# w1 loaded behind the first unit of x, later fills, and another count of gathers ahead

## The chip, the cores and the metric

One Trainium2 chip, one core. The metric is device time in microseconds, the median of three runs of the whole kernel.

## The reference

39 embedding tables of width D = 16 are gathered by ids for B = 1024 examples into x0 (1024, 39, 16). Three layers of a compressed interaction network follow, each with H = 128 outputs, and their sums over D go, with 16 dense features, through a small network:

```python
def cin_layer(X0, Xi, W, b):
    Wr = W.reshape(H, F0, Fi)
    return jnp.einsum('hjk,bjd,bkd->bhd', Wr, X0, Xi) + b[None, :, None]
...
for W, b in Ws:
    Xi = cin_layer(X0, Xi, W, b)
    res.append(Xi.sum(axis=2))
z = jnp.concatenate(res, axis=1)
h = jnp.concatenate([z, dense_ctx], axis=1)
h = relu(h @ W_top1 + b_top1); h = relu(h @ W_top2 + b_top2)
y = h @ W_top3
```

## The kernel before

The batch is cut into 8 tiles of 128 examples, a tile into 16 groups of 8 examples (8 x 16 = 128 columns (example, d)), four groups to a quarter. There are 32 quarters in the run, numbered 0 to 31 here; groups are numbered through, 0 to 127, as are the products of the groups. Quarters 0 and 1 are fetched as two half-size units each (units 0 to 3), every later quarter as one unit.

**How x comes in.** POOL gathers rows of the tables by indirect DMA (`gather`, L474 and L481): 5 gathers for each of units 0 to 3 (numbers 0 to 19), 10 for each later quarter (20 to 29 for quarter 2, 30 to 39 for quarter 3, and so on to 319). The text counts them from 1: gather 40 completes quarter 3. When all gathers of a unit have landed, SP writes them to DRAM in another order (`turned`, three DMAs, L334; of unit 0 ACT issues two), reads x_f back (L340) and, for quarters 1 and later, reads 18 pieces into `x_lay`, which has two halves for even and odd quarters (`fetch`, `lay_out`, L349). Quarter 0's x_lay is filled by TensorE instead: `first_fill` spreads x_f by matmuls with 0/1 matrices (L845, six fills in two halves, one half for each unit), and ACT and VectorE copy the results (`first_copy`, L357).

**What is computed for a group.** VectorE forms the products of field pairs (`products`, L696: z from x_lay). TensorE does layer 0 for a pair of groups (L857), ACT and VectorE split the result into a high and a low part (L521, L717). Layer 1 is 39 blocks of matmuls in three passes (w_hi x_hi, w_lo x_hi, w_hi x_lo; L866), in chunks of four blocks: five chunks go to ACT, which scales them (L540) and has POOL add them up (four adds, L490, `parts<-scaled` is the first), five to VectorE, which multiplies and adds them onto POOL's sum (`multiply_add`, L734) and reduces the four partial sums (`x2_sum`, L742). Layer 2 is one matmul G per group (L898), 39 matmuls per tile (L909) and the top network of the tile, all put between the chunks of the next tile's groups 2 to 5.

**What sets the order.** Every engine has a program written out by hand; the engines meet at semaphores alone. Group i on POOL: it waits for `s_x2` of group i - 2 (L496), does four adds, and issues `GATHERS[i]` gathers between them (L503). VectorE's turn i handles the chunks of group i - 1: multiply-add 0 (it waits for POOL's last add of group i - 1, L728), the products of group i + 4 (L754), the multiply-adds 1 to 4, the reduction. In the first four turns the products stand where `PRODUCTS_FIRST` (behind multiply-add 0) and `PRODUCTS_LATER` (at the end of the turn) put them. `products` waits for the 18 reads of its quarter (L691). TensorE's program for group i has five chunks of group i for ACT and five chunks of group i - 1 for VectorE (`ORDER`), with layer 0 of the next pair at `L0_PLACES`. A chunk for VectorE waits until its bank (one of three) is free (L886).

Gathers are issued ahead of all groups up to `AHEAD` (L130), and then by `GATHERS` (L131):

```python
AHEAD = 24
GATHERS = [3, 3] + [3, 2] * (TILES * GPT // 2 - 1)
```

**The start.** SP loads the first ids, the constants (identity, mask, biases, the 0/1 matrices `spread`), w0 in two halves, and the rest of the ids (L377 to L386). ACT issues the load of w1 (2.5 MB in four pieces, L650) as soon as the first ids are there, and casts it to w1_hi (`w1_high`, L644). VectorE makes w1_lo in 20 pieces (`w1_low`, L775). TensorE does plain matmuls on the identity until x_f is there (L1023, four behind each of the gathers 4 to 10, after all constants), the six fills, ten plain matmuls (L1029), layer 0 of pair 0, the transposes that give x_bd (L836), and then the groups. At the end eight plain matmuls (L1046) stand ahead of the last G (L1047).

Of the kernel before, what the change touches and what calls it, by code (L numbers as in the profile page):

```python
# [31 lines left out]
TILES = B // P  # L32
# [20 lines left out]
TURNS = 3  # L53
# [27 lines left out]
def make_units():  # L81

    units, first, b0, offset = [], 0, 0, 0
    while b0 < B:
# [21 lines left out]
LAST_AC, LAST_DC = 7, 3  # L106
LAST_ORDER = [("act", 0), ("act", 1), ("dve", 0), ("act", 2), ("dve", 1), ("act", 3), ("dve", 2), ("act", 4),
              ("dve", 3), ("act", 5), ("dve", 4), ("act", 6)]
WARM_LAST = 8
SLOTS = 5  # L110
STEPS = F - AC * JC
POOL_STEPS = AC - 1
# [6 lines left out]

L0_PLACES = [(0, 4), (0, 5), (0, 6), (0, 8), (0, 9), (1, 0), (1, 1)]  # L120
FILLS = NA + NB
PRODUCTS_FIRST = {1: 4, 3: 7}
PRODUCTS_LATER = {1: 5, 2: 6}
X_BD_PLACES = [13, 1, 6, 9]

W1_LOADS = 4
W1_PIECES = 20
W1_EARLY, W1_MIDDLE = 5, 10
WARM_FROM, WARM_TO, WARM_STEP, WARM_MORE = 4, 11, 4, 10
AHEAD = 24  # L130
GATHERS = [3, 3] + [3, 2] * (TILES * GPT // 2 - 1)  # L131

F32 = mybir.dt.float32
F32R = mybir.dt.float32r
# [33 lines left out]
def dve_j(t, i, m):  # L168

    first = JC * (act_chunks(t, i) + m)  # L170
    return range(first, min(first + JC, F))
# [17 lines left out]
def dlrm_cin_kernel(nc, tables, ids, bases, dense_t, w0a, w0b, b0, w1_t, b1, w2_t, b2,  # L189
                    wt1, bt1, wt2, bt2, wt3, identity, spreads, row_mask, turned, out):  # L190
    ctx = ExitStack()
    with ctx:
# [6 lines left out]
        def sem(name):  # L199
            return ctx.enter_context(nc.semaphore(name))  # L200
# [58 lines left out]

        last_h1_banks = [y_act[0], y_act[1], cin0_bank, y_dve[2]]  # L260
        last_h2_banks = [g_ps, y_dve[0]]
        first_banks = [y_dve[2], y_dve[0], y_dve[1], g_ps, y_act[1], y_act[0]]

        s_ids = sem("ids_loaded")
        s_ids_first = sem("first_ids_loaded")
# [5 lines left out]
        s_w1 = [sem(f"w1_loaded{n}") for n in range(W1_LOADS)]  # L271
        s_w0 = sem("w0_loaded")
        s_w2 = sem("w2_loaded")
        s_const = sem("consts_loaded")
        s_dense = sem("dense_loaded")
        s_top = sem("top_loaded")
# [94 lines left out]
        def _(sp):  # L371
            def load_ids(gs, loaded):

                sp.dma_start(ids_sb[:, gs], ids[:, gs]).then_inc(loaded, 16)
                sp.dma_start(bases_sb[:, gs], bases[:, gs]).then_inc(loaded, 16)

            load_ids(slice(0, FIRST_GATHERS), s_ids_first)  # L377
            sp.dma_start(ident[:, :], identity).then_inc(s_const, 16)
            sp.dma_start(mask[:, :], row_mask).then_inc(s_const, 16)
            sp.dma_start(b0_sb[:, :], b0).then_inc(s_const, 16)  # L380
            sp.dma_start(b2_sb[:, :], b2).then_inc(s_const, 16)
# [1 line left out]
            sp.dma_start(spread, spreads).then_inc(s_const, 16)  # L383
            sp.dma_start(w0_two[:, 0], w0a).then_inc(s_w0, 16)
            sp.dma_start(w0_two[:, 1], w0b).then_inc(s_w0, 16)
            load_ids(slice(FIRST_GATHERS, ALL_GATHERS), s_ids)  # L386

            def fetch_first(unit):

                sp.wait_ge(s_gather_first[unit], 16 * UNITS[unit].gathers)  # L390
                for which in range(1 if unit == 0 else TURNS):
                    write_turned(sp, unit, which)
                sp.wait_ge(s_turned, 16 * TURNS * (unit + 1))
                read_x_f(sp, unit, WRAP if unit < UPQ else F, s_xf_first[unit])
                if unit >= UPQ:
                    read_lays(sp, unit, s_lay_first[unit - UPQ])
# [65 lines left out]

            for unit in range(FIRST_UNITS):
                fetch_first(unit)
            sp.wait_ge(s_diag0, 2)
            load_diagonal(0, 0)
            tiles(sp, body)
# [47 lines left out]
        def _(act):  # L515
# [123 lines left out]
            def w1_high(n):  # L639

                js = w1_js(n, W1_LOADS)
                cols = slice(js.start * H, js.stop * H)
                act.wait_ge(s_w1[n], 16)
                nc.scalar.copy(w1_hi[:, cols], w1_raw[:, cols]).then_inc(s_w1hi, 1)  # L644

            act.wait_ge(s_ids_first, 32)
            for n in range(W1_LOADS):
                js = w1_js(n, W1_LOADS)
                cols = slice(js.start * H, js.stop * H)
                act.dma_start(w1_raw[:, cols], w1_t[:, cols]).then_inc(s_w1[n], 16)  # L650
            w1_high(0)
            act.wait_ge(s_gather_first[0], 16 * UNITS[0].gathers)
            for which in (1, 2):
                write_turned(act, 0, which)
            w1_high(1)
            for m in (0, 2):
                act.wait_ge(s_spread, m + 1)
                first_copy(nc.scalar.copy, m, s_first_act)
            w1_high(2)
            w1_high(3)  # L660
            for m in (3, 5):
                act.wait_ge(s_spread, m + 1)
                first_copy(nc.scalar.copy, m, s_first_act)
            act.wait_ge(s_const, 16 * 6)
            x1_high(0, 0)
            x_bd_copy(0, 0)
            act.wait_ge(s_w0sum, 1)
            act.wait_ge(s_bias, 2)
            tiles(act, body)
# [10 lines left out]
        def _(dve):  # L680
            def products(t, i):

                q = i // QG

                if t == 0 and q == 0:
                    dve.wait_ge(s_first_act, 2 + i // PAIR * 2)
                    dve.wait_ge(s_first_dve, 1 + i // PAIR)
                elif t == 0 and q == 1:
                    dve.wait_ge(s_lay_first[i // PAIR - UPQ], 16 * LAYOUTS)
                else:  # L690
                    wait(dve, s_lay[q % 2], t, 16 * LAYOUTS * QUARTERS // 2, 16 * LAYOUTS * (q // 2))  # L691
                wait(dve, s_cin0, t, PPT, i // PAIR - 1)
                cols = slice(i % QG * P, (i % QG + 1) * P)
                lay = x_lay[0:KR, q % 2, :, cols]
                to = z[0:KR, i // PAIR % 2, :, i % PAIR * P:(i % PAIR + 1) * P]
                nc.vector.tensor_tensor(to.rearrange("r (m n) c -> r m n c", m=NA),  # L696
                                        lay[:, 0:NA, :].unsqueeze(2).broadcast_to([KR, NA, NB, P]),
                                        lay[:, NA:NA + NB, :].unsqueeze(1).broadcast_to([KR, NA, NB, P]),
                                        ALU.mult).then_inc(s_z, 1)
# [45 lines left out]
            def body(t, first, last):  # L745
                for i in range(GPT):
                    before = (t, i - 1) if i > 0 else None if first else (t - 1, GPT - 1)
                    if before:
                        multiply_add(*before, 0)
                    if first and i < ZLEAD:  # L750
                        if i in PRODUCTS_FIRST:
                            products(t, PRODUCTS_FIRST[i])
                    elif not (last and i + ZLEAD >= GPT):
                        products(t, i + ZLEAD)  # L754
                    if before:
                        multiply_add(*before, 1)
                    if i % PAIR == PAIR - 1 and not (last and i + 1 >= GPT):
                        x1_low(t, (i + 1) // PAIR)
                    if before:
                        multiply_add(*before, 2)  # L760
                    if i % PAIR == PAIR - 1 and not (last and i + 1 >= GPT):
                        res0_sum(t, (i + 1) // PAIR)
                    if before:
                        multiply_add(*before, 3)
                        multiply_add(*before, 4)
                        x2_sum(*before)
                    if first and i in PRODUCTS_LATER:
                        products(t, PRODUCTS_LATER[i])

# [8 lines left out]
            def add_bases(gs):  # L778

                nc.vector.tensor_tensor(rows[:, gs], ids_sb[:, gs], bases_sb[:, gs], ALU.add).then_inc(s_rows, 1)  # L780
# [3 lines left out]
            nc.vector.memset(wt1_dense[:, :], 0.0).then_inc(s_pad, 1)  # L784
            nc.vector.memset(dense[:, :], 0.0).then_inc(s_pad, 1)
            nc.vector.memset(x_diag[:, :, :, :, :], 0.0).then_inc(s_diag0, 1)
            dve.wait_ge(s_const, 16 * 6)
            dve.wait_ge(s_diag0, 1)
            nc.vector.tensor_copy(x_diag[:, :, :, :, F].rearrange("p s g b -> p (s g) b"),
                                  mask[:, :].unsqueeze(1).broadcast_to([P, 2 * QG, GB])).then_inc(s_diag0, 1)  # L790
# [1 line left out]
            nc.vector.tensor_scalar(b2_16[:, :], b2_sb[:, :], float(D), None, ALU.mult).then_inc(s_bias, 1)  # L792
            dve.wait_ge(s_w0, 32)
            nc.vector.tensor_tensor(w0[:, :, :], w0_two[:, 0], w0_two[:, 1], ALU.add).then_inc(s_w0sum, 1)
            for n in range(W1_EARLY):
                w1_low(n)
            dve.wait_ge(s_ids, 32)
            add_bases(slice(FIRST_GATHERS, ALL_GATHERS))
            dve.wait_ge(s_spread, 2)
            first_copy(nc.vector.tensor_copy, 1, s_first_dve)  # L800
            products(0, 0)
            products(0, 1)
            dve.wait_ge(s_spread, 5)
            first_copy(nc.vector.tensor_copy, 4, s_first_dve)
            for n in range(W1_EARLY, W1_MIDDLE):
                w1_low(n)
            x1_low(0, 0)
            res0_sum(0, 0)
            products(0, 2)
            products(0, 3)  # L810
            for n in range(W1_MIDDLE, W1_PIECES):
# [9 lines left out]
        def _(pe):  # L821
# [62 lines left out]
            def dve_chunk(t, i, m):  # L884

                wait(pe, s_steps, t, GPT * STEPS, dve_steps(DC * i + DVE_FREE[m]))  # L886
                if t == 0 and i == 0:
                    pe.wait_ge(s_w1lo, w1_pieces(dve_j(t, i, m)))
                three_passes(y_dve[DVE_BANK[m]], i, dve_j(t, i, m)).then_inc(s_ydve, 1)

# [124 lines left out]
                            if i == X_BD_PLACES[0] and not last:  # L1015
                                x_stage_two(t + 1, 0)

            pe.wait_ge(s_const, 16 * 6)

            for n in range(WARM_FROM, WARM_TO):  # L1020
                pe.wait_ge(s_issued, n)
                for k in range(WARM_STEP):
                    nc.tensor.matmul(y_dve[1][:, 0:P], ident[:, :], ident[:, :], start=True, stop=True)  # L1023
            for half in range(2):
                pe.wait_ge(s_xf_first[half], 16)
                for m in range(half * FILLS // 2, (half + 1) * FILLS // 2):
                    first_fill(m)
            for k in range(WARM_MORE):
                nc.tensor.matmul(misc[:, 0:P], ident[:, :], ident[:, :], start=True, stop=True)  # L1029
            pe.wait_ge(s_w0sum, 1)  # L1030
# [1 line left out]
                layer0(0, 0, k)  # L1032
            x_two_waits(0, 0)
            x_stage_two(0, 0)
            pe.wait_ge(s_first_act, 4)
            pe.wait_ge(s_first_dve, 2)
            tiles(pe, body)
            t, early = TILES - 1, N1 // P - 1
            for m in range(LAST_DC):
# [80 lines left out]
```

## Time and profile before

| | us |
|---|---|
| three runs | 1325.41, 1328.99, 1329.3 |
| median | 1328.99 |
| profiled execution | 1326.99 |
| its span | 1325.2 |
| granted TensorE clock, mean | 0.994 of full |
| TensorE busy | 1300.6 (98%) |
| VectorE busy | 1070.2 (81%) |
| POOL busy | 1053.8 (80%) |
| ACT busy | 859.0 (65%) |

The span is the time from the first to the last instruction of the profiled execution; the 1.8 us around it belong to the measured time. TensorE's busy time counts queued matmuls, so 98% says that it always has work, not that it runs at its peak. PEclk in the windows is the granted clock of TensorE as a share of full speed, 2.4 GHz; 0.50 is the lower level, 1.2 GHz. A row of the timeline merges like instructions that follow each other (x12 is twelve of them). A float32 matmul leaves two records.

### The profile page before, as it was taken

The page shows a single profiled execution, that of the slowest core. Times are in us where ns is not written, and L with a number is a line of the kernel's source. Part 1 is how long each engine was busy: PE and PEld are TensorE (multiplying, and loading weights), DVE is VectorE, ACT ScalarE, POOL GpSimd, SP SyncE. Part 2 cuts the span into 40 slices and gives each one's busy share as a digit, 9 for nine tenths or more (in the row PEclk, how much of TensorE's full clock was granted, in tenths as well). Part 3 has the DMA queues.
Part 4 walks back from the last instruction along what each step waited for, and adds up shares of the span by engine and source line. Part 5 has one row for each costly group of instructions (what it writes and reads, how often), then busy time and mean ns, then how long its engine had stood idle before and what let it go on. Part 6 is the DMA issues. An engine that isn't in the chain of part 4 may idle for free.

```text
span 1325.2 us, 22899 instructions
## 1 busy us (share of the span) xinstructions
PE 1300.6 (98%) x6276; PEld 1075.6 (81%) x6276; DVE 1070.2 (81%) x2839; ACT 859.0 (65%) x2881; POOL 1053.8 (80%) x838
## 2 busy tenths in 40 slices
PE   5899999999999999999999999999999999999998
PEld 4678888888888878878888788888888888888887
DVE  3598996899968998689977999778996889968983
ACT  2476775677756776577756777566775677756673
POOL 6699996789957998589976898778996789957662
PEclk8999999999999999999999999999999999999999
DMA  5225222022221112222211222202222022221000
GB/s 150 40 56 173 55 56 55 8 51 56 56 54 43 34 41 52 55 54 54 42 34 40 55 56 55 54 5 56 55 56 55 7 52 56 56 54 39 20 0 1
DMA packets 132773, 66.01 MB, mean 50 GB/s; under 512 B 101199, under 2 KB 109081, under 8 KB 132517
## 3 DMA queue, kind: packets, MB, share of 16 engines
q1 hardware_dynamic: 121301, 59.32, 17.6%
q0 software_dynamic: 10240, 2.64, 2.6%
q10 hardware_dynamic: 1104, 2.59, 0.6%
q8 instruction: 50, 0.82, 0.3%
q14 instruction: 78, 0.64, 0.2%
HBM read 57.78 MB, written 4.13 MB: 47 GB/s over the span
## 4 chain that ended last, share of the span: by engine, by line
PE 92%; DVE 3%; POOL 2%; issue 2%; DMA 1%; ACT 1%; POOLq 0%; SPq 0%; DVEq 0%; ACTq 0%
PE y_act L866 32%; PE y_dve L866 30%; PE cin L857 14%; PE misc L909 5%; PE g_ps L898 5%; DVE parts L734 2%; POOL parts L490 2%; PE misc L921 1%; PE misc L931 1%; PE misc L836 1%; POOL emb L481 1%; DMA emb<-in_tables,rows 1%; PE misc L923 0%; ACT scaled L540 0%; DVE z L696 0%
## 5 line engine op out<-in xcount | busy, mean ns | idle before, releaser
L540 ACT ACTIVATE scaled<-y_act,x_bd 128x128 f32<-128x128 f32 x2568 | 725.9, 372 | 406.1 <-PE y_act L866 388.3
L734 DVE SCALAR_TENSOR_TENSOR parts<-y_dve,x_bd,parts 128x128 f32<-128x128 f32 x2424 | 666.3, 339 | 204.0 <-PE y_dve L866 194.4
L490 POOL TENSOR_TENSOR parts<-parts,scaled 128x512 f32<-128x512 f32 x386 | 576.4, 1493 | 112.7 <-ACT scaled L540 92.3
L481 POOL DMA_INDIRECT emb<-in_tables,rows x320 | 309.8, 968 | 57.3 <-POOL parts L490 26.5
L866 PE MATMUL y_act<-w_hi,x_hi 128*128 128x512 f32 x642 | 324.7, 506 | 1.7 <-DVE x_lo L717 1.0
L866 PE MATMUL y_dve<-w_hi,x_hi 128*128 128x512 f32 x638 | 285.9, 448 | 4.3 <-DVE parts L734 4.0
L857 PE MATMUL cin<-z,w 117*128 117x256 f32 (+1 forms) x896 | 266.0, 379 | 0.2 <-DVE z L696 0.2
L866 PE MATMUL y_act<-w_hi,x_lo 128*128 128x512 f32 x642 | 253.5, 395 | 0.0
L866 PE MATMUL y_act<-w_lo,x_hi 128*128 128x512 f32 x642 | 252.2, 393 | 0.0
L866 PE MATMUL y_dve<-w_hi,x_lo 128*128 128x512 f32 x638 | 244.0, 382 | 0.0
L866 PE MATMUL y_dve<-w_lo,x_hi 128*128 128x512 f32 x638 | 243.3, 381 | 0.0
L490 POOL TENSOR_TENSOR parts<-scaled 128x512 f32<-128x512 f32 x128 | 167.5, 1308 | 78.2 <-issue 36.6
L696 DVE TENSOR_TENSOR z<-x_lay 117x1024 f32<-117x1024 f32 x128 | 209.8, 1640 | 1.6 <-ACT x_lay L357 1.6
L857 PEld LDWEIGHTS cin<-z,w 117*128 117x128 f32 (+1 forms) x896 | 168.9, 190 | 33.1 <-DVE z L696 0.7
L742 DVE TENSOR_REDUCE x<-parts 128x128 f32<-128x640 f32 x128 | 166.9, 1304 | 4.4
L866 PEld LDWEIGHTS y_dve<-w_hi,x_hi 128*128 128x128 f32 x638 | 120.2, 188 | 37.7 <-DVE parts L734 16.8
L866 PEld LDWEIGHTS y_act<-w_hi,x_hi 128*128 128x128 f32 x642 | 120.9, 188 | 35.0 <-ACT scaled L540 8.5
L866 PEld LDWEIGHTS y_act<-w_hi,x_lo 128*128 128x128 f32 x642 | 120.9, 188 | 27.1
L866 PEld LDWEIGHTS y_act<-w_lo,x_hi 128*128 128x128 f32 x642 | 121.9, 190 | 21.5
L866 PEld LDWEIGHTS y_dve<-w_lo,x_hi 128*128 128x128 f32 x638 | 120.8, 189 | 21.4
L866 PEld LDWEIGHTS y_dve<-w_hi,x_lo 128*128 128x128 f32 x638 | 120.0, 188 | 21.2
L529 ACT COPY g_sb<-g_ps 128x320 f32<-128x320 f32 x128 | 96.4, 753 | 6.3 <-PE g_ps L898 6.3
(79 smaller groups left out, 622.0 us busy)
## 6 DMA issues: line engine op xcount, KB each, us to landing
x_lay<-turned SPq DMA_DIRECT2D x540, 78.0 KB
emb<-in_tables,rows POOLq DMA_INDIRECT x320, 5.6
x_diag<-x_bd SPq DMA_DIRECT2D x256, 9.8 KB
w<-in_w_t SPq DMA_DIRECT2D x1, 2496.0 KB, 9.3
x_f<-turned SPq DMA_DIRECT2D x30, 78.0 KB
turned<-emb SPq DMA_DIRECT2D x30, 72.0 KB
g_sb<-in_w_t ACTq DMA_DIRECT2D x3, 640.0 KB, 11.0
turned<-emb SPq DMA_DIRECT2D x30, 48.0 KB
```

The lines of the kernel that those rows point to most:

```text
L481: nc.gpsimd.indirect_dma_start(out=emb[:, q % RING, n % GQ * D:(n % GQ + 1) * D], out_offset=None, in_=tables, in_offset=bass.IndirectOffs ...
L490: nc.gpsimd.tensor_tensor(out_, a, b, ALU.add).then_inc(s_pool, 1)
L529: nc.scalar.copy(g_sb[:, :, GB * i:GB * i + GB].rearrange("k j b -> k b j"), g_ps[:, 0:GB * FJ].rearrange("k (b j) -> k b j", b=GB)).then_ ...
L540: ins = nc.scalar.activation(to[:, k * H:(k + 1) * H], y_act[(AC * i + m) % ACT_BANKS][:, k * H:(k + 1) * H], ACT.Copy, scale=x_bd[:, i, j ...
L696: nc.vector.tensor_tensor(to.rearrange("r (m n) c -> r m n c", m=NA), lay[:, 0:NA, :].unsqueeze(2).broadcast_to([KR, NA, NB, P]), lay[:, N ...
L734: nc.vector.scalar_tensor_tensor(out=acc, in0=bank[:, k * H:(k + 1) * H], scalar=x_bd[:, i, j:j + 1], in1=acc, op0=ALU.mult, op1=ALU.add). ...
L742: nc.vector.tensor_reduce(x2[:, i % 2, :], parts[:, first:first + JC + 1, :].rearrange("p s h -> p h s"), AX_X, ALU.add).then_inc(s_x2, 1)
L836: ins = nc.tensor.transpose(misc[:, k * F:(k + 1) * F], x_f[0:F, GB * g:GB * g + GB, :], ident[0:F, 0:F])
L857: ins = nc.tensor.matmul(cin0, w0[0:rows, k, :], z[0:rows, pair % 2, k, :], start=(k == 0), stop=(k == KT - 1))
L866: ins = nc.tensor.matmul(bank[:, 0:hi - lo], x[:, i % 4 * P:(i % 4 + 1) * P], w[:, lo:hi], start=(p == 0), stop=(p == 2))
L898: nc.tensor.matmul(g_ps[:, 0:GB * FJ], x2[:, i % 2, :], x_diag[:, q % 2, i % QG, :, :], start=True, stop=True).then_inc(s_g, 1)
L909: ins = nc.tensor.matmul(misc[:, 0:P], w2[:, j, :], g_sb[:, j, :], start=(j == 0), stop=(j == F - 1))
```

## The change

The load of w1 is issued by ACT when unit 0's `turned` is written, not at the start. SP loads the rest of the ids behind the x_f read of unit 0. TensorE's plain matmuls begin once the identity is there, behind the first gather. The second half of the fills stands behind layer 0 of pair 0 and the transposes, in other banks, and VectorE makes all three copies of it. ACT and VectorE take their shares of w1_hi and w1_lo in another order. The gathers ahead are 22, none is issued in group 0 and two in group 1. Products 8 to 11 stand later than before in VectorE's turns 5 to 7. At the end there are 15 plain matmuls ahead of the last G.

```diff
-WARM_LAST = 8
+WARM_LAST = 15
...
-PRODUCTS_FIRST = {1: 4, 3: 7}
-PRODUCTS_LATER = {1: 5, 2: 6}
+PRODUCTS_FIRST = {1: 4, 3: 7, 6: 9, 7: 11}
+PRODUCTS_LATER = {1: 5, 2: 6, 5: 8, 6: 10}
...
-W1_EARLY, W1_MIDDLE = 5, 10
-WARM_FROM, WARM_TO, WARM_STEP, WARM_MORE = 4, 11, 4, 10
-AHEAD = 24
-GATHERS = [3, 3] + [3, 2] * (TILES * GPT // 2 - 1)
+W1_MIDDLE = 10
+WARM_FROM, WARM_TO, WARM_STEP, WARM_MORE = 1, 11, 4, 10
+AHEAD = 22
+GATHERS = [0, 2, 3, 3] + [3, 2] * (TILES * GPT // 2 - 2)
...
-        first_banks = [y_dve[2], y_dve[0], y_dve[1], g_ps, y_act[1], y_act[0]]
+        first_banks = [y_dve[2], y_dve[0], y_dve[1], g_ps, y_dve[2], y_dve[0]]
...
-            sp.dma_start(ident[:, :], identity).then_inc(s_const, 16)
+            sp.dma_start(ident[:, :], identity).then_inc(s_ident, 16)
...
-            load_ids(slice(FIRST_GATHERS, ALL_GATHERS), s_ids)
...
                 fetch_first(unit)
+                if unit == 0:
+                    load_ids(slice(FIRST_GATHERS, ALL_GATHERS), s_ids)
...
-            act.wait_ge(s_ids_first, 32)
+            act.wait_ge(s_gather_first[0], 16 * UNITS[0].gathers)
+            for which in (1, 2):
+                write_turned(act, 0, which)
+            act.wait_ge(s_turned, 16 * TURNS)
             for n in range(W1_LOADS):
                 js = w1_js(n, W1_LOADS)
                 cols = slice(js.start * H, js.stop * H)
                 act.dma_start(w1_raw[:, cols], w1_t[:, cols]).then_inc(s_w1[n], 16)
-            w1_high(0)
-            act.wait_ge(s_gather_first[0], 16 * UNITS[0].gathers)
-            for which in (1, 2):
-                write_turned(act, 0, which)
-            w1_high(1)
             for m in (0, 2):
                 act.wait_ge(s_spread, m + 1)
                 first_copy(nc.scalar.copy, m, s_first_act)
+            w1_high(0)
+            w1_high(1)
+            act.wait_ge(s_const, 16 * 5)
+            x1_high(0, 0)
+            x_bd_copy(0, 0)
             w1_high(2)
             w1_high(3)
-            for m in (3, 5):
-                act.wait_ge(s_spread, m + 1)
-                first_copy(nc.scalar.copy, m, s_first_act)
-            act.wait_ge(s_const, 16 * 6)
-            x1_high(0, 0)
-            x_bd_copy(0, 0)
...
-                    if first and i < ZLEAD:
+                    if first and i < 2 * ZLEAD:
                         if i in PRODUCTS_FIRST:
                             products(t, PRODUCTS_FIRST[i])
...
-            for n in range(W1_EARLY):
-                w1_low(n)
-            dve.wait_ge(s_ids, 32)
-            add_bases(slice(FIRST_GATHERS, ALL_GATHERS))
             dve.wait_ge(s_spread, 2)
             first_copy(nc.vector.tensor_copy, 1, s_first_dve)
             products(0, 0)
             products(0, 1)
-            dve.wait_ge(s_spread, 5)
-            first_copy(nc.vector.tensor_copy, 4, s_first_dve)
-            for n in range(W1_EARLY, W1_MIDDLE):
+            dve.wait_ge(s_ids, 32)
+            add_bases(slice(FIRST_GATHERS, ALL_GATHERS))
+            for n in range(W1_MIDDLE // 2):
                 w1_low(n)
             x1_low(0, 0)
             res0_sum(0, 0)
+            for n in range(W1_MIDDLE // 2, W1_MIDDLE):
+                w1_low(n)
+            for m in range(FILLS // 2, FILLS):
+                dve.wait_ge(s_spread, m + 1)
+                first_copy(nc.vector.tensor_copy, m, s_first_dve)
             products(0, 2)
...
-            for half in range(2):
-                pe.wait_ge(s_xf_first[half], 16)
-                for m in range(half * FILLS // 2, (half + 1) * FILLS // 2):
-                    first_fill(m)
+            pe.wait_ge(s_const, 16 * 5)
+            pe.wait_ge(s_xf_first[0], 16)
+            for m in range(FILLS // 2):
+                first_fill(m)
...
             x_two_waits(0, 0)
             x_stage_two(0, 0)
-            pe.wait_ge(s_first_act, 4)
-            pe.wait_ge(s_first_dve, 2)
+            pe.wait_ge(s_first_act, 2)
+            pe.wait_ge(s_first_dve, 1)
+            for m in range(FILLS // 2, FILLS):
+                first_fill(m)
             tiles(pe, body)
```

## Rows read from the trace of the kernel before

**Rows 1.** The page, part 4: the chain that ended last, share of the span by engine.

```profile
PE 92%; DVE 3%; POOL 2%; issue 2%; DMA 1%; ACT 1%; POOLq 0%; SPq 0%; DVEq 0%; ACTq 0%
```

**Rows 2.** The chain that ended last, in order of time, 0 to 60 us: start us, us, what.

```profile
8.83 7.29 DMA emb<-in_tables,rows
...
21.40 1.81 DMA x_f<-turned
```

**Rows 3.** The timeline, 0 to 60 us: start us, us, engine, line, operation, count [idle before <-releaser].

```profile
16.14 0.38 SPq L334 DMA_DIRECT2D turned<-emb  x1
...
23.25 4.19 PE L845 MATMUL y_dve<-x_f,scaled 60*117 60x256 f32 x12 [1.87 <-DMA x_f<-turned]
...
34.38 0.95 POOL L481 DMA_INDIRECT emb<-in_tables,rows  x1 [0.30 <-issue]
...
35.93 3.19 PE L857 MATMUL cin<-z,w 117*128 117x256 f32 x14
...
42.73 3.44 DVE L775 TENSOR_TENSOR w_lo<-g_sb,w_hi 128x256 fp32r<-128x256 f32 x10
...
43.77 3.53 POOL L490 TENSOR_TENSOR parts<-scaled 128x512 f32<-128x512 f32 x1 [8.45 <-ACT scaled L540]
...
53.73 1.13 DVE L734 SCALAR_TENSOR_TENSOR parts<-y_dve,x_bd,parts 128x128 f32<-128x128 f32 x4 [7.56 <-POOL parts L490]
```

**Rows 4.** The same view, POOL alone, 60 to 190 us.

```profile
82.09 0.96 POOL L481 DMA_INDIRECT emb<-in_tables,rows  x1
...
92.57 1.30 POOL L490 TENSOR_TENSOR parts<-scaled 128x512 f32<-128x512 f32 x1
...
100.15 0.96 POOL L481 DMA_INDIRECT emb<-in_tables,rows  x1
...
118.47 0.95 POOL L481 DMA_INDIRECT emb<-in_tables,rows  x1
```

**Rows 5.** The same view, the DMA issues of SP's queue alone, whole span.

```profile
102.50 1.51 SPq L334 DMA_DIRECT2D turned<-emb  x3
...
105.96 7.38 SPq L349 DMA_DIRECT2D x_lay<-turned  x18
...
138.92 1.51 SPq L334 DMA_DIRECT2D turned<-emb  x3
...
211.13 1.50 SPq L334 DMA_DIRECT2D turned<-emb  x3
...
260.69 1.50 SPq L334 DMA_DIRECT2D turned<-emb  x3
```

**Rows 6.** The same view, DVE alone, 0 to 140 us.

```profile
100.84 1.11 DVE L734 SCALAR_TENSOR_TENSOR parts<-y_dve,x_bd,parts 128x128 f32<-128x128 f32 x4
...
120.21 1.60 DVE L696 TENSOR_TENSOR z<-x_lay 117x1024 f32<-117x1024 f32 x1
```

**Rows 7.** The waits of DVE over the whole span: us in total, times, longest us.

```profile
DVE z L696 <- ACT x_lay L357: 1.6, 1, 1.6
```

**Rows 8.** The timeline, DVE alone, 1225 to 1242 us.

```profile
1233.56 1.48 DVE L696 TENSOR_TENSOR z<-x_lay 117x1024 f32<-117x1024 f32 x1
...
1239.48 1.29 DVE L742 TENSOR_REDUCE x<-parts 128x128 f32<-128x640 f32 x1
```

**Rows 9.** Windows of 1 us: length, busy us (instructions) by engine, PEclk, DMA share, GB/s.

```profile
24.00:25.00 1.00, 1.00 (x5) 0.85 (x4) 0.00 (x0) 0.58 (x1) 0.69 (x2) 0.79 0.18 16
...
34.00:35.00 1.00, 1.00 (x7) 1.00 (x7) 0.00 (x0) 0.00 (x0) 0.69 (x2) 0.59 0.47 92
...
58.00:59.00 1.00, 0.80 (x4) 0.80 (x5) 1.00 (x5) 0.00 (x0) 0.85 (x2) 0.86 0.03 8
...
62.00:63.00 1.00, 1.00 (x6) 0.84 (x5) 1.00 (x2) 0.84 (x4) 1.00 (x1) 0.93 0.16 8
```

**Rows 10.** The timeline, 1285 to 1326 us, all engines.

```profile
1302.83 1.95 PE L1046 MATMUL misc<-ident 128*128 128x128 f32 x16
...
1306.62 0.81 PE L898 MATMUL g_ps<-x_diag,x 128*128 128x320 f32 x2 [1.84 <-DVE x L742]
```

More of the change, by code:

```diff
@@ L273, in dlrm_cin_kernel @@
         s_w2 = sem("w2_loaded")
+        s_ident = sem("identity_loaded")
         s_const = sem("consts_loaded")
@@ L685, in products @@
                 if t == 0 and q == 0:
-                    dve.wait_ge(s_first_act, 2 + i // PAIR * 2)
-                    dve.wait_ge(s_first_dve, 1 + i // PAIR)
+                    dve.wait_ge(s_first_act, 2)
+                    dve.wait_ge(s_first_dve, 1 + i // PAIR * (FILLS // 2))
                 elif t == 0 and q == 1:
@@ L786, in _ @@
             nc.vector.memset(x_diag[:, :, :, :, :], 0.0).then_inc(s_diag0, 1)
-            dve.wait_ge(s_const, 16 * 6)
+            dve.wait_ge(s_const, 16 * 5)
             dve.wait_ge(s_diag0, 1)
@@ L887, in dve_chunk @@
                 if t == 0 and i == 0:
+                    pe.wait_ge(s_first_dve, 1 + FILLS // 2)
                     pe.wait_ge(s_w1lo, w1_pieces(dve_j(t, i, m)))
@@ L1016, in body @@
                                 x_stage_two(t + 1, 0)
-            pe.wait_ge(s_const, 16 * 6)
+            pe.wait_ge(s_ident, 16)
             for n in range(WARM_FROM, WARM_TO):
```

## The prediction

> **What bounds the kernel now.** I read the page's chain first: TensorE ends it over 92% of the span [rows 1], so a microsecond counts in full only where it moves TensorE's work. Then the first 60 us, where TensorE is still held up, and last the waits of VectorE in the steady part.
>
> In the start, unit 0's fifth and last gather is issued at 8.83 us, yet lands 7.29 later, at 16.12 [rows 2]: the w1 load issued ahead shares the DMA engines. The three writes of `turned` take from 16.14 to 21.40, and x_f is there at 23.2 [rows 2, 3]. TensorE spreads it from 23.25, layer 0 of the first pair runs from 35.93, and VectorE's first multiply-add, from which the steady part goes on, starts at 53.73 after waiting for POOL [rows 3].
>
> In the steady part a quarter's data passes through four engines. Quarter 3 of tile 0 shows it. POOL issues its last gather (number 40) in group 5, at 100.15 [rows 4]. SP writes `turned` at 102.50, issues 18 reads of x_lay from 105.96 to 113.34, and VectorE forms product 12 at 120.21 [rows 5, 6]. The last read is issued at about 112.93 (7.38 / 18 before the end); with the 1.81 us that the x_f read took from issue to landing [rows 2] it lands at 114.7. From that gather to x_lay it is therefore **14.6 us**, and the product, placed two groups behind, has 5.5 us to spare. So VectorE never waits for x_lay: its only wait at the products is 1.6 us, for ACT at the start [rows 7].
>
> **The change part by part.** *w1 behind unit 0.* The gathers then meet only the constants and w0. In the steady part SP follows its last gather by 2.35 us (100.15 to 102.50) [rows 4, 5] instead of 7.3. At most 5 us are won here, at least none, and I take 4.9, as the constants are small beside w1. The writes of `turned` took 5.3 us with w1 on the queues and 3.5 in the steady part up to the reads of x_lay, an x_f issue included [rows 5]; I take 3.0. Unit 0's x_f would be there at 16.0, but the longer warm-up holds TensorE: gathers are issued every 1.25 us (0.95 and 0.30) [rows 3], so the tenth is out at 16.0 as before, and four warm-up matmuls follow it. Fills begin at **17.0 instead of 23.25**. The rest of the ids moves on SP behind unit 0's read; SP would stand there waiting for unit 1's gathers, and gather 20, the first to need them, is due at 8.83 + 16 x 1.25 = 28.8: nothing.
>
> *Second half of the fills behind layer 0.* Before, six fills and ten plain matmuls lie between 23.25 and 35.93. Three fills took 4.19 us, mostly at half clock (it fell in the microsecond from 24 and rose in that from 34) [rows 3, 9]; TensorE is now busy up to them, and at layer 0's 3.19 / 14 us a record they take 2.7. A copy and two products of at most 1.6 [rows 6] follow, so layer 0 runs from 23 to 26, 13 us earlier. The transposes and three more fills end at 29.2. Unit 1's x_f could be late, as its gathers and writes now run beside w1: by unit 0's old pace (7.3, 5.3 and 1.8 us behind the tenth gather at 15.1) it lands at 29.5, 3 us late; by the steady pace it costs nothing. That bounds w1 itself too, first needed behind those fills. VectorE has a copy, products 2 and 3 and ten pieces of w1_lo (3.44) left and ends at 37. POOL's first add ended 1.1 us behind those pieces (47.30 after 46.17) [rows 3]: now 38.2.
>
> *No gather in group 0.* Two gathers stood between POOL's four adds. The other three, 1.30 each [rows 4] with 0.1 between, now bring the first multiply-add to 42.4: the start gives **11.3 us**, from 8 (unit 1 late) to 12.3 (without the warm-up's 1.0). Of the 22 gathers ahead, the last is issued two places before that at 34.38 [rows 3] and doesn't hold the first add.
>
> *The gathers' counts.* Here is the main term. `AHEAD` and `GATHERS` sum to 30 gathers by the end of group 1 before, 40 by 5, 50 by 9; after, 30 by 3, 40 by 7, 50 by 11, as both lists go on with 3, 2. **From there every gather is two groups later, for good.** Products 8 to 11 are moved back too and keep their distance: gather 30 would go where the one at 82.09 stood, be in x_lay by 96.7, and product 8, at the end of VectorE's turn 5 (100.84), finds it [rows 4, 6]. But products 12 and later stay. Gather 40 is now the last of group 7, where the row at 118.47 stands [rows 4], after the add that lets VectorE begin turn 8. Product 12 is wanted at 120.21 [rows 6] and its x_lay lands at 118.47 + 14.6 = 133.1. VectorE waits 12.9 us, in order; behind it stand the turn's other multiply-adds, for whose banks TensorE's last chunk waits, and the reduction (`s_x2`) that POOL needs two groups on. It recurs in each quarter 3 to 31: **29 waits** of about 13.
>
> What does a quarter take then? Count from the landing. (a) VectorE ends the turn: product to reduction, 1233.56 to 1240.77, **7.2 us** [rows 8]. (b) POOL did one group ahead during the wait; the next needs that reduction. Three groups up to the last gather: 92.57 to 118.47, **25.9 us** [rows 4]. (c) Gather to landing, **14.6**. Sum 47.7, with the hand-overs **48 us**, against 36.4 now (102.50 to 138.92) [rows 5]. A quarter that holds the tile's layer 2 and top takes 49.6 now (211.13 to 260.69), 13.2 more [rows 5]. TensorE idles mostly inside the wait, where that work is not yet due, so I add 12: **60**, bounds 48 and 61.2. For the plain quarter I take the bounds 46 (each of POOL's 12 adds 0.15 quicker than now) and 51 (the clock, below).
>
> *15 matmuls at the end.* 16 records took 1.95 us from 1302.83; 30 end at 1306.5, just before the last G at 1306.62 [rows 10], so the pause of 1.8 us there goes. Behind the pause that ended in the microsecond from 58 the clock was half until that from 62, some 3.4 us [rows 9]. The same saved here is worth **1.7 us**, or nothing at the least.
>
> **Sum.** Quarter 3's x_lay lands at 133.1 - 11.3 = 121.8. To quarter 31 it is 28 quarters, 7 of them with a top: 21 x 48 + 7 x 60 = 1428. From product 124 at 1233.56 [rows 8] to the span's end at 1325.2 are 91.6, less 1.7. Span 1639.7. The profiled execution takes 1.8 us more than its span and is 2.0 under the median of the three runs: **1643 us**.
>
> **The rivals.** *Hidden gathers, faster.* If the engines ran far enough ahead, the later gathers would cost nothing: 1328.99 - 11.3 - 1.7 = 1316. What decides is whether x_lay lands before VectorE's turn reaches the product; 5.5 us of slack against a delay of 18.3 (100.15 to 118.47) [rows 4] speaks against it. Chance 0.06. The Trainium skill ("Trainium Kernel Development and Optimization", Best Practices) advises double buffers so that DMA overlaps compute; x_lay has two halves and emb a ring of four, and by that rule alone the time would be the 1316. The trace agrees only as long as the gather is issued early, as it is before.
>
> *A shorter quarter.* If POOL's group after the wait didn't need VectorE's reduction, (a) drops out: 41 and 53 us, 1643 - 28 x 7 = 1447. Against it stands the semaphore in the code. Chance 0.05.
>
> *The clock.* TensorE would pause some 10 us a quarter. Behind the pause of 1.87 before the fills the clock was half for 10 us, behind that at 58 for 3.4 [rows 3, 9]. I reckon with the short one, 1.7 us of lost work, which POOL's groups about hide. The long one loses 5.1: quarters of 51 and 65, or 1643 + 21 x 3 + 7 x 5 = 1741. Chance 0.08. The Trainium skill ("TensorE: Matmul & The Clock Gate", "HAM oscillation — how this bites in real kernels") describes bursts of matmuls that start slow again after each DMA wait, which would make this 0.08 larger. Both pauses here agree with it, at different prices.
>
> *The early x isn't early.* If constants and w0 alone hold unit 0's gathers as long, the start gives nothing: 1654. Chance 0.05.
>
> **The numbers.** The forecast has 0.76. The range 1570 to 1745 takes in quarters of 46 with tops at 57.5 (1643 - 21 x 2 - 7 x 2.5 = 1583, and some for the start), the clock case and the late x. A measurement can tell about 0.3%. Faster: 0.05 of the hidden case; same: 0.01 of it, if the start gave nothing either; slower: the rest, 0.94.
>
> **What would show it.** In VectorE's waits a new row, the product for x_lay's DMA, 29 times and near 390 us; SP's writes of `turned` 48 us apart, and 60 once a tile; the first multiply-add near 42 us; TensorE's busy share near 80%. No such wait, or writes still 36 apart, would prove me wrong; 41 apart is the shorter quarter; half clock for 10 us of every quarter is the clock case.

## The result, and the profile after

The changed kernel takes **1698.0 us** (median of four runs, 1694.6 to 1702.2) against 1328.2 for the kernel before on the same chip: a ratio of 1.279, with a 95% interval of 1.277 to 1.281. It is slower by 370 us. The forecast was 1643 with a range of 1570 to 1745.

The profiled execution has a span of 1698.5 us. First the page, parts 1, 2 (the granted clock in 40 slices) and 4 (the chain; for before see [rows 1]):

```profile
PE 1372.0 (81%) x6314; PEld 1122.0 (66%) x6314; DVE 1049.4 (62%) x2841; ACT 859.6 (51%) x2879; POOL 1018.9 (60%) x838
...
PEclk9998889988899888898888988899988889888899
...
PE 55%; SPq 15%; DMA 13%; POOL 6%; issue 5%; ACT 3%; DVE 2%; POOLq 0%; DVEq 0%; ACTq 0%
```

TensorE's share of the chain has fallen from 92% to 55%; SP's queue and the DMAs, nearly absent before, hold 28%. VectorE, POOL and ACT are busy about as long as before, and idle 370 to 410 us more. The waits (us in total, times, longest us) name who waits for whom; before, VectorE's products waited once, 1.6 us for ACT [rows 7]:

```profile
POOL parts L492 <- issue: 420.3, 65, 15.3
DVE z L695 <- DMA x_lay<-turned: 385.7, 30, 14.1
PE y_dve L866 <- DVE parts L733: 308.9, 30, 12.1
```

The middle row is the cause and the other two follow from it, as the experiments bear out. VectorE stands at a product because x_lay is not there. TensorE stands because a bank of `y_dve` is not read. POOL stands because the reduction behind that product is not done; "issue" there means only that the profile found no releaser. Its long waits end 8 to 9 us after VectorE's (141.06 after 131.97). One quarter shows it in the timeline (start us, us, engine, line, operation [idle before <-releaser]), DVE, POOL and SP in turn, from product 12 to product 16:

```profile
131.97 1.23 DVE L695 TENSOR_TENSOR z<-x_lay 117x1024 f32<-117x1024 f32 x1 [14.02 <-DMA x_lay<-turned]
133.12 3.96 DVE L733 SCALAR_TENSOR_TENSOR parts<-y_dve,x_bd,parts 128x128 f32<-128x128 f32 x15
137.11 1.26 DVE L741 TENSOR_REDUCE x<-parts 128x128 f32<-128x640 f32 x1
...
181.81 1.22 DVE L695 TENSOR_TENSOR z<-x_lay 117x1024 f32<-117x1024 f32 x1 [13.07 <-DMA x_lay<-turned]
...
141.06 1.30 POOL L492 TENSOR_TENSOR parts<-scaled 128x512 f32<-128x512 f32 x1 [15.30 <-issue]
...
166.92 0.96 POOL L483 DMA_INDIRECT emb<-in_tables,rows  x1
...
169.18 1.51 SPq L335 DMA_DIRECT2D turned<-emb  x3
172.32 0.30 SPq L341 DMA_DIRECT2D x_f<-turned  x1
172.67 7.39 SPq L350 DMA_DIRECT2D x_lay<-turned  x18
```

Read it as one loop. Product 12 starts at 131.97 and the reduction ends at 138.37 (6.4 us). POOL's next group starts at 141.06 (2.7). Its last gather of the quarter goes out at 166.92 (25.9). SP follows, and product 16 starts at 181.81 (14.9). The sum is 49.84 us. Taking these starts for all 29 products that waited so gives 28 intervals: the 21 plain ones have a mean of 50.17 us = 6.40 + 2.38 + 26.21 + 15.18; the seven with a layer 2 and top have 60.46.

The 2.7 between reduction and POOL's add needs TensorE and ACT, and the clock (windows of 1 us: busy us of each engine (instructions), PEclk, DMA share, GB/s):

```profile
125.00:126.00 1.00, 0.00 (x0) 0.00 (x0) 0.00 (x0) 0.00 (x0) 0.76 (x1) 0.90 0.65 195
126.00:127.00 1.00, 0.00 (x0) 0.00 (x0) 0.00 (x0) 0.00 (x0) 0.00 (x0) 0.50 0.68 193
...
138.00:139.00 1.00, 1.00 (x4) 0.81 (x3) 0.37 (x1) 0.93 (x4) 0.00 (x0) 0.50 0.88 340
139.00:140.00 1.00, 1.00 (x6) 0.83 (x4) 0.00 (x0) 0.22 (x1) 0.00 (x0) 0.78 1.02 396
140.00:141.00 1.00, 1.00 (x6) 0.81 (x5) 0.09 (x1) 1.00 (x5) 0.00 (x0) 1.00 1.07 382
```

```profile
134.29 0.69 PE L866 MATMUL y_dve<-w_hi,x_hi 128*128 128x384 f32 x1 [12.05 <-DVE parts L733]
...
137.12 0.63 PE L866 MATMUL y_act<-w_hi,x_lo 128*128 128x512 f32 x1
...
140.94 0.39 PE L866 MATMUL y_act<-w_lo,x_hi 128*128 128x512 f32 x1
...
139.78 1.14 ACT L542 ACTIVATE scaled<-y_act,x_bd 128x128 f32<-128x128 f32 x4 [0.85 <-PE y_act L866]
```

The second fence is the timeline of TensorE and ACT. TensorE pauses from 122.24 to 134.29. The granted clock falls to 1.2 GHz near the end of 125 and is back at 2.4 GHz only in 139, so TensorE works its first 5 us after the pause at half clock (0.63 us a matmul instead of 0.39). It is late with the chunks of `y_act`, ACT with the scaling, POOL with the next group.

At the end the longer warm-up (L1049) does what it was forecast to do. The last G follows after a gap of 0.29 us; it waited 1.8 us before:

```profile
1677.64 3.51 PE L1049 MATMUL misc<-ident 128*128 128x128 f32 x30
1681.45 0.81 PE L899 MATMUL g_ps<-x_diag,x 128*128 128x320 f32 x2 [0.29 <-DVE x L741]
...
1683.05 8.97 PE L910 MATMUL misc<-g_sb,w 128*128 128x128 f32 x78 [0.34 <-ACT g_sb L531]
```

From that G to the end of the span it is 17.1 us, 18.6 before (1306.62 to 1325.2 [rows 10]).

### The profile page after: what moved, and what is told of

It reads as the page before. It is cut to its first block, busy times and chain, and to the rows that moved or that the text cites. A ratio compares the mean times of both kernels' runs of the same rounds, so it can differ in the third digit from the quotient of the medians.

```text
span 1698.5 us, 22978 instructions
## 1 busy us (share of the span) xinstructions
PE 1372.0 (81%) x6314; PEld 1122.0 (66%) x6314; DVE 1049.4 (62%) x2841; ACT 859.6 (51%) x2879; POOL 1018.9 (60%) x838
## 3 DMA queue, kind: packets, MB, share of 16 engines
q10 hardware_dynamic: 1104, 2.59, 0.4%
## 4 chain that ended last, share of the span: by engine, by line
PE 55%; SPq 15%; DMA 13%; POOL 6%; issue 5%; ACT 3%; DVE 2%; POOLq 0%; DVEq 0%; ACTq 0%
PE y_act L866 19%; PE y_dve L866 17%; SPq L350 12%; PE cin L857 9%; DMA emb<-in_tables,rows 5%; POOL parts L492 4%; DMA turned<-emb 4%; PE misc L910 4%; DMA x_lay<-turned 4%; ACT scaled L542 3%; PE g_ps L899 2%; DVE parts L733 2%; SPq L335 2%; POOL emb L483 2%; PE misc L922 1%
## 5 line engine op out<-in xcount | busy, mean ns | idle before, releaser
L492 POOL TENSOR_TENSOR parts<-parts,scaled 128x512 f32<-128x512 f32 x386 | 544.3, 1410 | 131.5 <-ACT scaled L542 111.5
L695 DVE TENSOR_TENSOR z<-x_lay 117x1024 f32<-117x1024 f32 x128 | 183.0, 1431 | 386.6 <-DMA x_lay<-turned 385.7
L866 PE MATMUL y_act<-w_hi,x_hi 128*128 128x512 f32 x642 | 344.8, 537 | 0.1
L857 PE MATMUL cin<-z,w 117*128 117x256 f32 (+1 forms) x896 | 291.9, 411 | 5.9 <-DVE z L695 5.9
L866 PE MATMUL y_act<-w_lo,x_hi 128*128 128x512 f32 x642 | 262.7, 409 | 0.0
L866 PE MATMUL y_act<-w_hi,x_lo 128*128 128x512 f32 x642 | 261.7, 408 | 0.0
L857 PEld LDWEIGHTS cin<-z,w 117*128 117x128 f32 (+1 forms) x896 | 187.0, 210 | 43.5 <-DVE z L695 6.0
L866 PEld LDWEIGHTS y_act<-w_hi,x_hi 128*128 128x128 f32 x642 | 128.3, 200 | 38.7 <-ACT scaled L542 11.2
L866 PEld LDWEIGHTS y_act<-w_hi,x_lo 128*128 128x128 f32 x642 | 127.3, 198 | 29.9
L866 PEld LDWEIGHTS y_act<-w_lo,x_hi 128*128 128x128 f32 x642 | 128.8, 201 | 24.6 <-issue 0.2
```

Of the source, the lines that this page charges most:

```text
L492: nc.gpsimd.tensor_tensor(out_, a, b, ALU.add).then_inc(s_pool, 1)
L857: ins = nc.tensor.matmul(cin0, w0[0:rows, k, :], z[0:rows, pair % 2, k, :], start=(k == 0), stop=(k == KT - 1))
L866: ins = nc.tensor.matmul(bank[:, 0:hi - lo], x[:, i % 4 * P:(i % 4 + 1) * P], w[:, lo:hi], start=(p == 0), stop=(p == 2))
```

## The experiments

Theory A: all of the loss comes from the gathers being two groups late in every quarter from 3 on. Its rivals: the start or the moved products bring a good part of it; the loss is a threshold and not proportional to the lateness; the clock's part is large.

### The old counts in the changed kernel

```diff
-PRODUCTS_FIRST = {1: 4, 3: 7, 6: 9, 7: 11}
-PRODUCTS_LATER = {1: 5, 2: 6, 5: 8, 6: 10}
-AHEAD = 22
-GATHERS = [0, 2, 3, 3] + [3, 2] * (TILES * GPT // 2 - 2)
+PRODUCTS_FIRST = {1: 4, 3: 7}
+PRODUCTS_LATER = {1: 5, 2: 6}
+AHEAD = 24
+GATHERS = [3, 3] + [3, 2] * (TILES * GPT // 2 - 1)
...
-                    if first and i < 2 * ZLEAD:
+                    if first and i < ZLEAD:
```

> The changed kernel with the old counts of gathers (24 ahead, 3 and 3, then 3, 2) and the old places of the products; all else of the change stays. Theory A (the later gathers make the whole loss): no wait of VectorE for x_lay, writes of turned about 36 us apart again, 1319 us (1314 to 1324): the start's gain less two gathers in group 0, and 1.5 at the end. Theory B (the loss lies in the late w1, the moved fills or the warm-up): stays over 1600 us.

Measured: **1316.4 us** (1315.7 to 1319.6, five runs), ratio to before 0.992 (0.990 to 0.993). No product waits for x_lay, and SP's writes stand 36.6, 36.1 and 36.6 us apart again (the timeline, SP's queue):

```profile
57.43 1.51 SPq L335 DMA_DIRECT2D turned<-emb  x3
...
94.03 1.51 SPq L335 DMA_DIRECT2D turned<-emb  x3
...
130.12 1.51 SPq L335 DMA_DIRECT2D turned<-emb  x3
...
166.73 1.50 SPq L335 DMA_DIRECT2D turned<-emb  x3
```

So the loss goes with counts and places; what is left of the change gains 11 us.

### The new counts in the kernel before

The same lines in the kernel before; its start and end stay.

```diff
-PRODUCTS_FIRST = {1: 4, 3: 7}
-PRODUCTS_LATER = {1: 5, 2: 6}
-AHEAD = 24
-GATHERS = [3, 3] + [3, 2] * (TILES * GPT // 2 - 1)
+PRODUCTS_FIRST = {1: 4, 3: 7, 6: 9, 7: 11}
+PRODUCTS_LATER = {1: 5, 2: 6, 5: 8, 6: 10}
+AHEAD = 22
+GATHERS = [0, 2, 3, 3] + [3, 2] * (TILES * GPT // 2 - 2)
...
-                    if first and i < ZLEAD:
+                    if first and i < 2 * ZLEAD:
```

> The kernel before with only the new counts of gathers and the new places of products 8 to 11. Theory A: 29 waits of 13 to 14 us at the products, quarters of 50 us, 1709 us (1700 to 1715), so slower than the whole change by the start's gain of 9 and the end's 1.5. Theory B: within 20 us of the kernel before.

Measured: **1715.4 us** (1712.9 to 1717.7), ratio 1.292 (1.290 to 1.294), by 0.4 above the range. The wait is the same (waits of DVE):

```profile
DVE z L696 <- DMA x_lay<-turned: 391.1, 30, 14.2
```

The plain quarters have a mean of 50.4 here (49.5 to 51.6). Counts and places alone bring the whole loss, whatever the start.

### One group late instead of two

```diff
-GATHERS = [0, 2, 3, 3] + [3, 2] * (TILES * GPT // 2 - 2)
+GATHERS = [0, 4, 4] + [2, 3] * (TILES * GPT // 2 - 1)
```

Gather 40 is then the last of group 6, between 5 (before) and 7 (after).

> The changed kernel with gathers one group late, not two: 22 ahead, then 0, 4, 4, then 2, 3 in turn, so that 30 are out by the end of group 2, 40 by group 6. Theory A, by the sum over the quarter (6.4 for the turn's rest, two of POOL's groups up to the last gather 17.3, gather to landing 14.9, and 0 to 2.7 for TensorE's restart): 38.6 to 41.3 us a quarter, waits of 4 to 5 us, 1400 us in all (1365 to 1440). Rival (any lateness locks the engines to the same long quarter): about 1690 us.

Measured: **1449.8 us** (1440.0 to 1452.7), ratio 1.089 (1.086 to 1.092). That is 10 above the range, and far from what a threshold would give. The waits of DVE, and then its timeline:

```profile
DVE z L695 <- DMA x_lay<-turned: 121.2, 29, 5.9
```

```profile
120.25 1.23 DVE L695 TENSOR_TENSOR z<-x_lay 117x1024 f32<-117x1024 f32 x1 [4.28 <-DMA x_lay<-turned]
...
160.71 1.22 DVE L695 TENSOR_TENSOR z<-x_lay 117x1024 f32<-117x1024 f32 x1 [4.65 <-DMA x_lay<-turned]
```

The same 29 waits, but 4.2 us each instead of 13.3. The mean plain quarter is 42.45 us = 7.61 + 1.80 + 17.22 + 15.83: the third term has lost one group of POOL, 9.0 us. From product 12 to product 124 it takes 1240.7 us here, 1113.4 in the kernel before and 1476.8 in the changed one. Over these 28 quarters, those with a top included, the first group costs 4.5 us a quarter and the second another 8.4: the first also used up the 5.5 us of slack. The 1.80 between reduction and POOL's add lies within the 0 to 2.7 that I had allowed for it; too small were product to reduction (7.61 against 6.4) and gather to product (15.83 against 14.9). Why these two grew was not tried.

### Plain matmuls in the pause

```diff
                         elif before:
+                            if m == 4 and i in (0, 8, 12) and GPT * t + i >= 8 and GPT * t + i <= 120:
+                                for k in range(FILLER):
+                                    nc.tensor.matmul(misc[:, 0:P], ident[:, :], ident[:, :], start=True, stop=True)
                             dve_chunk(*before, m)
```

FILLER is 48. This adds matmuls whose result nobody reads, in 22 of the 29 pauses. TensorE is then idle there for 0.5 to 2.0 us only.

> The changed kernel with 48 plain matmuls on the identity ahead of the VectorE chunk at which TensorE pauses, in 22 of the 29 quarters (where the bank misc is free). Theory A with the clock as the piece that the prediction left out: the granted clock stays at 1.00 through the pause, POOL's next group starts at VectorE's reduction and not 2.7 us later, 22 quarters lose 2.5 us each: 1643 us (1630 to 1660). Rival (the 2.7 us are something else than the clock): 1698 us, no change.

Measured: **1668.4 us** (1664.5 to 1678.3), ratio 1.257 (1.253 to 1.262): 30 less than the changed kernel, and 8 above the range. The timeline, DVE and POOL:

```profile
132.01 1.29 DVE L742 TENSOR_REDUCE x<-parts 128x128 f32<-128x640 f32 x1
...
133.57 1.30 POOL L493 TENSOR_TENSOR parts<-scaled 128x512 f32<-128x512 f32 x1 [13.02 <-DVE x L742]
```

POOL now starts 0.27 us after the reduction, and the releaser that the profile names is the reduction itself. In 18 of the 21 intervals that begin with a filled pause the gap is 0.23 to 0.27, in the other three 1.9; in the seven that begin with an empty one it is still 2.1 to 2.8. In the 18 the first matmuls of the next chunks for ACT take 0.39 us; in the three and in the seven they take 0.63, as the granted clock had fallen to 0.50 again (in the three, about a microsecond behind the pause's end). So 2.1 of the 2.4 us were TensorE's restart at half clock, and they go when its clock is kept up. The quarter gains less: the 14 plain ones that begin with a filled pause fall from 49.85 to 48.7, the seven with a top from 60.46 to 58.8, and the seven with an empty pause rise from 50.8 to 51.3, as the way from gather to product grew from 15.2 to 15.8. What made that longer was not tried. Of the 30 us, 24 come from the 28 quarters; 5 from before the first filled pause, which the added matmuls do not touch (product 12 at 126.88 instead of 131.97; below); 1.4 from behind the last.

### More gathers ahead, none in group 0

```diff
-AHEAD = 24
-GATHERS = [3, 3] + [3, 2] * (TILES * GPT // 2 - 1)
+AHEAD = 27
+GATHERS = [0, 3] + [3, 2] * (TILES * GPT // 2 - 1)
```

From here on no version has the two groups of delay: this one has the old sums of gathers from group 1 on, the others have the old counts. But for that of the places alone, the edit shown is against the version with the old counts. Group 0 is as empty as in the change, but no gather of a later group moves.

> The changed kernel with 27 gathers ahead, none in group 0, 3 in group 1, then 3, 2 as before (30 by the end of group 1), products in their old places. If the two gathers in group 0 hold the first multiply-add, as the prediction had it, 1314 us and the first multiply-add 2 us earlier than with the old counts (44.71). If VectorE's pieces of w1_lo hold it (they end at 44.4 in the changed kernel, with or without those gathers), the first multiply-add stays at 44 to 45 and the time at 1316 (1315 to 1318).

Measured: **1316.4 us** (1315.5 to 1316.8), ratio 0.991 (0.990 to 0.993), where the old counts gave 1316.4. The timeline, DVE and POOL:

```profile
35.52 3.44 DVE L774 TENSOR_TENSOR w_lo<-g_sb,w_hi 128x256 fp32r<-128x256 f32 x10
44.93 1.13 DVE L733 SCALAR_TENSOR_TENSOR parts<-y_dve,x_bd,parts 128x128 f32<-128x128 f32 x4 [5.97 <-POOL parts L492]
...
39.21 1.28 POOL L492 TENSOR_TENSOR parts<-scaled 128x512 f32<-128x512 f32 x1
40.64 4.16 POOL L492 TENSOR_TENSOR parts<-parts,scaled 128x512 f32<-128x512 f32 x3
```

The 27 gathers keep POOL until 39.1; its four adds follow without a gap, and the first multiply-add starts at 44.93, with the old counts at 44.71. Where the gathers stand, ahead or between, makes no difference. The time came as in the second case that I had set, but not for its reason: VectorE's pieces of w1_lo ended at 39.0 here, and the multiply-add waited for POOL.

### The new places of the products alone

The changed kernel with the old counts and its own places:

```diff
-AHEAD = 22
-GATHERS = [0, 2, 3, 3] + [3, 2] * (TILES * GPT // 2 - 2)
+AHEAD = 24
+GATHERS = [3, 3] + [3, 2] * (TILES * GPT // 2 - 1)
```

> The changed kernel with the old counts of gathers, the new places of products 8 to 11 kept. Theory: no wait for x_lay, but TensorE waits some 4 us for products 8 and 9 at layer 0 of pair 4, and runs at half clock behind it: 1322 us (1319 to 1325), 5 to 7 more than with the old places (1316.4). Rival: the places are free as long as the x_lay is there, 1316.

Measured: **1320.7 us** (1318.9 to 1322.2), ratio 0.994 (0.992 to 0.995): 4.3 more than with the old places. In the timeline TensorE waits at layer 0 for products 8 and 9, which it didn't with the old places:

```profile
96.16 0.70 PE L857 MATMUL cin<-z,w 117*128 117x256 f32 x2 [2.59 <-DVE z L695]
```

x_lay was there in time, so the 2.6 us are the price of the place itself, and behind them the granted clock is 0.50 from 97 to 100. The profiled execution is 5.7 us longer than that of the old counts. From its first multiply-add to VectorE's turn 8 it takes 69.5 us instead of 65.5, which is the wait and the half clock; another 1.8 stood in its start (first multiply-add at 46.50 instead of 44.71), which the places do not touch.

### w1 loaded at the start again

```diff
-            act.wait_ge(s_gather_first[0], 16 * UNITS[0].gathers)
-            for which in (1, 2):
-                write_turned(act, 0, which)
-            act.wait_ge(s_turned, 16 * TURNS)
+            act.wait_ge(s_ids_first, 32)
             for n in range(W1_LOADS):
                 js = w1_js(n, W1_LOADS)
                 cols = slice(js.start * H, js.stop * H)
                 act.dma_start(w1_raw[:, cols], w1_t[:, cols]).then_inc(s_w1[n], 16)
+            act.wait_ge(s_gather_first[0], 16 * UNITS[0].gathers)
+            for which in (1, 2):
+                write_turned(act, 0, which)
```

> The old counts and places in the changed kernel, and the load of w1 issued at the start again; fills, warm-up and the end stay changed. Theory: unit 0's last gather lands at about 16, x_f at 23, and the first multiply-add comes 4 to 6 us later than 44.71: 1321 us (1319 to 1323). Rival: moving the fills gives the gain, and the w1 load none: 1316.

Measured: **1324.0 us** (1322.5 to 1324.6), ratio 0.997 (0.995 to 0.998): 7.6 more than the old counts alone and 1 above the range. The chain in order of time:

```profile
8.82 7.47 DMA emb<-in_tables,rows
16.32 0.39 ACTq L335
...
16.74 3.98 DMA turned<-emb
20.73 1.63 DMA x_f<-turned
...
22.50 5.44 PE y_dve L845 x12
```

Unit 0's gather lands at 16.3 again, as before [rows 2]. So beside the rest of the change the load behind unit 0 is worth 7.6 us, and that rest (fills, warm-up, order of the casts, the end) the 4.7 by which this version is still under before. The first multiply-add comes at 53.91, 9.2 us later than with the load behind unit 0, where I had 4 to 6: VectorE's last ten pieces of w1_lo start 6.6 us later (41.97) and take 12.0 us instead of 7.4, while a wait of 1.95 for POOL falls away. What slows the pieces here was not tried.

### Eight warm-up matmuls at the end

```diff
-WARM_LAST = 15
+WARM_LAST = 8
```

> The old counts and places in the changed kernel, and 8 plain matmuls ahead of the last G as before. Theory: TensorE pauses 1.8 us before the last G, half clock for 3.2 us behind it, 1.5 us from the last G to the end: 1318 us (1317 to 1319). Rival: 1316.4, no difference.

Measured: **1317.4 us** (1316.7 to 1320.1), ratio 0.992 (0.991 to 0.994). The 1.0 us over the version with 15 is within the interval, so the times alone don't settle it. The timeline does:

```profile
1293.64 1.95 PE L1049 MATMUL misc<-ident 128*128 128x128 f32 x16
1297.42 0.81 PE L899 MATMUL g_ps<-x_diag,x 128*128 128x320 f32 x2 [1.83 <-DVE x L741]
...
1299.01 10.16 PE L910 MATMUL misc<-g_sb,w 128*128 128x128 f32 x78
```

The pause of 1.83 is back, and layer 2 takes 10.16 instead of the 8.97 of the changed kernel. From the last G to the end of the span it is 18.3 us, with 15 warm-up matmuls 17.0 (1297.59 to 1314.6).

## Why the prediction was right, and where it was off

**The mechanism was right.** Late gathers make the product wait in order, POOL needs the reduction behind it, and the lateness comes back in every quarter: 29 waits forecast from product 12 on, and 29 there, 385 us in all against 390 (the thirtieth, of 0.69, is product 8's). The old counts take the loss away and the counts alone bring it. The two rivals in which this loop isn't closed (hidden gathers, a shorter quarter) are refuted by the same rows. The forecast span was 1639.7 and the measured one is 1698.5; these 58.8 us are four terms that were mis-sized.

**The plain quarter: 48 forecast, 50.17 measured, 45.5 us over 21.** From product to reduction it takes 6.40 (forecast 7.2), over POOL's groups 26.21 (25.9), from gather to product 15.18 (14.6). The step that failed is the hand-over: 2.38 us against the 0.3 that I left for it. The prediction said that the work lost behind TensorE's pause is "1.7 us of lost work, which POOL's groups about hide". They can't hide it: POOL's next add is fed by that same work, through ACT. The clock rival thus had the right cause with a price too high: 10 us at half clock and 5.1 us lost, against some 4 to 6 us at half clock and 2.1 us of the hand-over (2.38 less the 0.25 with filled pauses, which show the cause). Its sign, half clock for 10 us of every quarter, is met all the same: the clock is at half from the end of 125 to 139, but some 8 of these 13 us lie in the pause, where TensorE has nothing to do. The Trainium skill ("TensorE: Matmul & The Clock Gate", "HAM oscillation — how this bites in real kernels") tells of bursts of matmuls that start slow after each DMA wait; this trace agrees, with some 4 to 6 us at half clock behind each of the 29 pauses of 7.5 to 12.1 us, which go back to a DMA by way of VectorE.

**The quarter with a top: 60 forecast, 60.46 measured**, 3.2 us over seven.

**The start: product 12 at 121.8 forecast, at 131.97 measured, 10.2 us.** It divides by three rows. The first multiply-add came at 44.41 instead of 42.4 (2.0). From it to VectorE's turn 8 (116.85) it took 72.4 us, before 65.5 (53.73 [rows 3] to 119.18), which is 7.0. And the last gather, at 116.15, was 15.8 before the product and not 14.6 (1.2). The second part is the step on products 8 to 11, which "are moved back too and keep their distance", and for which the sum has no term. They do cost time. The timeline of the changed kernel, DVE and then TensorE:

```profile
91.24 2.12 DVE L695 TENSOR_TENSOR z<-x_lay 117x1024 f32<-117x1024 f32 x1 [0.69 <-DMA x_lay<-turned]
...
94.32 1.24 DVE L695 TENSOR_TENSOR z<-x_lay 117x1024 f32<-117x1024 f32 x1
...
95.62 1.22 PE L857 MATMUL cin<-z,w 117*128 117x256 f32 x2 [4.28 <-DVE z L695]
...
98.98 1.05 PE L857 MATMUL cin<-z,w 117*128 117x256 f32 x2
...
101.11 0.99 PE L857 MATMUL cin<-z,w 117*128 117x256 f32 x2
```

x_lay of quarter 2 comes 0.69 us late for product 8, which takes 2.12 us (1.21 with the places alone). Layer 0 needs product 9 too, so TensorE pauses for 4.28, and its clock is halved until 101.9. I had asked whether VectorE would find the data, and not when TensorE wants the products. In the run with filled pauses x_lay was just in time here, TensorE waited 2.59 as with the places alone, but at full clock, and product 12 came 5.1 us earlier. None of the added matmuls stands ahead of that, so a part of this term differs from execution to execution.

**Inside the start.** w1 behind unit 0 does what was said: `turned` is written from 12.43, 3.7 us after the gather at 8.77 instead of 7.3 [rows 2], so the rival in which the early x isn't early is refuted. The first fills start at 17.46 (forecast 17.0), layer 0 at 23.47 (23). Unit 1's x_f was late, as the named bound had it (the transposes wait 2.19 for it, until 28.92), and w1_lo took 7.79 us instead of 3.44; so VectorE was done at 44.5 and not at 37, and held the first multiply-add. *No gather in group 0*, the step that I reckoned with for the last microseconds of the start, gave nothing: the first multiply-add comes at 44.71 with such gathers, where POOL holds it, and at 44.41 without, where VectorE's pieces do. With the old counts the start and the end are worth 11 us together, where I had 11.3 and 1.7.

**The end: 1.7 forecast, 1.5 measured** in the changed kernel, 1.3 in the comparison with eight.

## What to carry to other kernels

Two buffers hide a transfer only if its first step is issued early enough, so count in groups: here the way from gather to product takes 15 us and the slack was 5.5, one group is 9, and two groups of delay cost 13 us in each quarter, because the engine that issues the next gather waits for the one that is late. When a list of counts is re-cut, compare its running sums with the old ones at each point of use; a shift of the sum stays for the whole run. And put a price on the restart behind any pause of TensorE wherever the engine next in line feeds on the matmuls that come right after it.

The version with the old counts and the rest of the change is faster than both kernels, by 11 us than the one before (0.992 of its time, 0.990 to 0.993).

## What the runs showed of the hardware

Ten pieces of w1_lo on VectorE took 3.44 us beside POOL's gathers (the run with more gathers ahead), and also before the change, where it was POOL's first add that took 3.53 instead of 1.3 [rows 3]. In the changed kernel it is the other way round; the timeline, DVE and POOL:

```profile
36.70 7.79 DVE L774 TENSOR_TENSOR w_lo<-g_sb,w_hi 128x256 fp32r<-128x256 f32 x10
...
37.71 1.55 POOL L492 TENSOR_TENSOR parts<-scaled 128x512 f32<-128x512 f32 x1 [5.57 <-ACT scaled L542]
39.41 4.12 POOL L492 TENSOR_TENSOR parts<-parts,scaled 128x512 f32<-128x512 f32 x3
```

POOL's adds keep nearly their pace (1.55, then 1.37 each) and VectorE loses 4.4 us. VectorE's pieces began first both times, 1.0 us ahead of POOL's add. Which of the two gives way was not foreseen, and no run here shows what decides it. The Trainium skill ("SBUF — State Buffer", "SBUF: two separate sides") states that a VectorE operation with two SBUF inputs and a reading GpSimd operation exclude each other for a whole instruction. These rows agree that both lose nothing apart and one loses much together.
